# Attention and mixture-of-experts block: rounded queries on ScalarE, norm in three groups, a third score bank, and second-layer sums with features on partitions

### What does this kernel compute?

```python
# x (8,128,256), ctx (8,128,64): keys and values are both ctx, 8 KV heads of 8 features, 32 query heads
def attention(q, k, v):                      # S = 128, D = 8, G = 4
    qh = q.reshape(B, S, KV, G, D).transpose(0, 2, 3, 1, 4)
    kh = k.reshape(B, S, KV, D).transpose(0, 2, 1, 3)
    vh = v.reshape(B, S, KV, D).transpose(0, 2, 1, 3)
    scores = einsum('bkgsd,bktd->bkgst', qh, kh) / sqrt(D)
    out = einsum('bkgst,bktd->bkgsd', softmax(scores), vh)
    return out.transpose(0, 3, 1, 2, 4).reshape(B, S, E)

def ffn(xf):                                 # T = 1024 tokens, 32 routed experts of 128, shared width 256
    s = sigmoid(xf @ Wr.T + br)              # 8 groups of 4; best 4 groups, then best 6 experts
    gate = 2.5 * normalised s of the chosen experts, 0 elsewhere
    moe = sum over e of gate[:, e, None] * (square(relu(xf @ W1[e].T)) @ W2[e].T)
    return square(relu(xf @ Ws1.T)) @ Ws2.T + moe

x = x + attention(layernorm(x), ctx, ctx)
x = x + ffn(layernorm(x))
```

### Which lines change?

The first norm's moments and reciprocal roots are made in three groups (batches 0 and 1, 2 and 3, 4 to 7) instead of two; the statistics of batches 2 to 7 move from one run ahead of the first batch's maxima to places between maxima. The rounded parts of the queries of batches 0 to 2 are all written by ScalarE (`direct_hi`) instead of by VectorE for 0 and 2; the constant rows of `k_pad` are written after the first copies of queries. The second-pass scores use three banks (2, 3, 6) instead of two; the transposed shifts move from bank 6 to bank 4, which the transposed queries use too, and the waits of both follow from that; the next batch's first queries are turned one step earlier. `layer2` takes the weights as the stationary side and 512 columns of activations as the moving side: 12 matmuls an expert, sums with features on partitions. At the end two engines copy the sums to SBUF, TensorE turns them (16 transposes into banks 4 to 7), and the residual is added from there.

```diff
+        ffnT = v_all[:, :, :].rearrange("p (c b) d -> p c (b d)", c=C)
...
+        WEIGHT_BANK = ((2, 3, 6, 2, 3, 6, 2, 3), (6, 2, 3, 6, 2, 3, 6, 3))
...
             def queries(b, p, f):
 
                 if f == 0 and isinstance(b, int) and b < DIRECT:
-                    pe.wait_ge(q_first_ready, b + 1)
+                    pe.wait_ge(q_direct_hi_ready, 2 * (b + 1))
+                    pe.wait_ge(q_first_ready[p], b // 2 + 1)
                 elif f == 0:
                     pe.wait_ge(q_split_ready, b - DIRECT + 1)
-                wait_reuse(pe, t1_copied, FILLS * b + f)
+                wait_reuse(pe, t2_copied, KVH * (b - 1) + f)
                 cols = qsplit[p][:, :, :, :].rearrange("p h t d -> p (h t d)")
                 for g in range(GROUP):
                     at = (GROUP * f + g) * QROWS
@@ -325,11 +329,11 @@
                                      start=True, stop=True)
                 last.then_inc(t1_done, 1)
 
-            def last_use(p, n):
...
-            def turn_shift(b, half):
+            def turn_shift(b, half, more=True):
 
                 pe.wait_ge(shift_ready, KVH * b + half + 1)
-                wait_reuse(pe, t2_copied, KVH * b + half)
+                pe.wait_ge(t1_copied, FILLS * (b + 1) + (half + 1 if more else 0))
                 for g in range(GROUP):
-                    last = pe.matmul(ps[0:SROWS, 6, g * P:(g + 1) * P],
+                    last = pe.matmul(ps[0:SROWS, 4, g * P:(g + 1) * P],
                                      shift_split[:, half, g, :, :].rearrange("p r k -> p (r k)"), ident_r[:, :],
                                      start=True, stop=True)
                 last.then_inc(t2_done, 1)
@@ -359,8 +363,8 @@
                 half, k = divmod(n, KV4)
                 if k == 0:
                     pe.wait_ge(t2_copied, KVH * b + half + 1)
-                wait_reuse(pe, probs_ready, KV * b + n - 1)
-                pe.matmul(ps[:, 2 + n % 2, :], k_pad[p][0:KROWS, half, k, :],
+                wait_reuse(pe, probs_ready, KV * b + last_use(WEIGHT_BANK, p, n) + 1)
+                pe.matmul(ps[:, WEIGHT_BANK[p][n], :], k_pad[p][0:KROWS, half, k, :],
...
+                    if more and n == KV - 3:
+                        queries(b + 1, 1 - p, 0)
                     if n == KV - 2:
-                        if more:
-                            queries(b + 1, 1 - p, 0)
-                        turn_shift(b, 0)
+                        turn_shift(b, 0, more)
                         if back:
...
+            def turn_sums(h):
+
+                pe.wait_ge(ffnT_ready[h], C)
+                for n in range(2 * h, 2 * h + 2):
+                    for m in range(2):
+                        b = 2 * n + m
+                        for c in range(C):
+                            last = pe.transpose(ps[:, 4 + n, (2 * m + c) * P:(2 * m + c + 1) * P],
+                                                ffnT[:, c, b * P:(b + 1) * P], ident)
+                    last.then_inc(yT_done, 1)
...
-                for b in range(B):
-                    for k, (w, a) in enumerate(((w2_hi, act_hi), (w2_hi, act_lo), (w2_lo, act_hi))):
-                        last = pe.matmul(ps[:, b // 2, b % 2 * E_DIM:(b % 2 + 1) * E_DIM], a[p][:, b * P:(b + 1) * P],
-                                         w[p][:, :, :].rearrange("p c d -> p (c d)"),
-                                         start=first and k == 0 and b % 2 == 0, stop=final and k == 2 and b % 2 == 1)
-                    if final and b % 2 == 1:
-                        last.then_inc(sums_done, 1)
+                for h in range(2):
+                    toks = slice(h * HALF, (h + 1) * HALF)
+                    for c in range(C):
+                        for k, (w, a) in enumerate(((w2_hi, act_hi), (w2_hi, act_lo), (w2_lo, act_hi))):
+                            last = pe.matmul(ps[:, 2 * c + h, :], w[p][:, c, :], a[p][:, toks],
+                                             start=first and k == 0, stop=final and k == 2)
+                        if final:
+                            last.then_inc(sums_done, 1)
                 if not final:
                     last.then_inc(l2_done, 1)
...
                 layer2(FINAL, j)
+            for h in range(2):
+                turn_sums(h)
...
-                eng.activation(qT[p][QROWS:KROWS, 1, :, :].rearrange("p g q -> p (g q)"), ps[0:SROWS, 6, :], ACT.Copy) \
+                eng.activation(qT[p][QROWS:KROWS, 1, :, :].rearrange("p g q -> p (g q)"), ps[0:SROWS, 4, :], ACT.Copy) \
                    .then_inc(t2_copied, 1)
...
+            def weights_of(b, p, ns):
 
                 for n in ns:
                     if n % KV4 == 0:
                         wait_reuse(eng, pv_done, KVH * b - 1 + n // KV4)
                     eng.wait_ge(st_done, KV * b + n + 1)
-                    eng.activation(probs[:, n, :], ps[:, 2 + n % 2, :], ACT.Exp, scale=SOFTMAX_SCALE).then_inc(probs_ready, 1)
+                    eng.activation(probs[:, n, :], ps[:, WEIGHT_BANK[p][n], :], ACT.Exp, scale=SOFTMAX_SCALE).then_inc(probs_ready, 1)
...
-            def attention(i, step, late=True, more=True, splits=(), guess=False):
+            def attention(i, step, late=True, more=True, splits=(), guess=False, direct=False):
 
                 b, p = 2 * i + step, step % 2
-                weights_of(b - 1, range(0, 2))
+                if direct:
+                    direct_hi(b + 1, 1 - p, 0)
+                weights_of(b - 1, 1 - p, range(0, 2))
+                if direct:
+                    direct_hi(b + 1, 1 - p, 2)
                 copy_queries(b, p, 1)
                 if late:
                     values_of(b - 2)
-                weights_of(b - 1, range(2, 3))
+                weights_of(b - 1, 1 - p, range(2, 3))
                 copy_shift(b - 1, 1 - p)
-                weights_of(b - 1, range(3, 4))
+                weights_of(b - 1, 1 - p, range(3, 4))
                 if guess:
-                    guess_of(2, 1, slice(0, B // 2))
-                weights_of(b - 1, range(4, 6))
+                    guess_of(3, 1, slice(0, B // 2))
+                weights_of(b - 1, 1 - p, range(4, 5))
                 for n in splits[1:]:
                     q_hi_of(n - 1)
                 if more:
                     copy_queries(b + 1, 1 - p, 0)
-                weights_of(b - 1, range(6, KV))
+                weights_of(b - 1, 1 - p, range(5, KV))
                 for n in splits[-1:]:
                     q_hi_of(n)
...
+            def direct_hi(b, p, term):
+
+                eng.wait_ge(q_norm_ready, b + 1)
+                if b > 1:
+                    eng.wait_ge(t1_done, FILLS * (b - 1))
+                eng.activation(qsplit[p][:, :, term, :], xn[:, b, :].rearrange("p (h d) -> p h d", d=HD),
+                               ACT.Copy).then_inc(q_direct_hi_ready, 1)
+
+            def k_ones(n):
+
+                eng.activation(k_pad[n][QROWS:KROWS, :, :, :], own_shift.unsqueeze(1).unsqueeze(3)
+                               .to_broadcast([SROWS, KVH, KV4, P]), ACT.Copy).then_inc(k_ones_ready, 1)
+
             k_hi_of(0)
             eng.wait_ge(ident_loaded, 16)
             eng.activation(ident_r[:, :], ident, ACT.Copy).then_inc(ident_r_ready, 1)
             k_hi_of(1)
+            direct_hi(0, 0, 0)
+            direct_hi(0, 0, 2)
+            direct_hi(1, 1, 0)
+            copy_queries(0, 0, 0)
+            direct_hi(1, 1, 2)
+            copy_queries(0, 0, 1)
             eng.wait_ge(masks_loaded, 16 * (KV4 + 2))
-            for n in range(2):
-                eng.activation(k_pad[n][QROWS:KROWS, :, :, :], own_shift.unsqueeze(1).unsqueeze(3)
-                               .to_broadcast([SROWS, KVH, KV4, P]), ACT.Copy).then_inc(k_ones_ready, 1)
-            eng.wait_ge(q_norm_ready, 2)
-            for term in (0, 2):
-                eng.activation(qsplit[1][:, :, term, :], xn[:, 1, :].rearrange("p (h d) -> p h d", d=HD),
-                               ACT.Copy).then_inc(q_second_hi_ready, 1)
-            for f in range(FILLS):
-                copy_queries(0, 0, f)
-            guess_of(1, 0, slice(EARLY, B))
-            for n in range(EARLY, len(KEY_PARTS)):
+            k_ones(0)
+            k_hi_of(2)
+            guess_of(1, 0, slice(EARLY, 4))
+            k_ones(1)
+            for n in range(EARLY + 1, len(KEY_PARTS)):
                 k_hi_of(n)
             for j in (-2, -1):
                 w1_hi_of(0, j)
                 w2_hi_of(0, j)
             copy_queries(1, 1, 0)
-            attention(0, 1, late=False, splits=(0,))
+            attention(0, 1, late=False, splits=(0,), direct=True)
+            guess_of(2, 0, slice(4, B))
             attention(1, 0, splits=(1, 2))
...
-            guess_of(3, 1, slice(B // 2, B))
...
+            for h in range(2):
+                eng.wait_ge(sums_done, C * h + 2)
+                eng.activation(ffnT[:, 1, h * HALF:(h + 1) * HALF], ps[:, 2 + h, :], ACT.Copy).then_inc(ffnT_ready[h], 1)
...
-            def split_hi(b, p):
```

(108 more changed lines are left out.)

### What does the profiler show before the change?

How to read it: one execution, slowest core, us unless ns; L and a number is a source line. 1 busy time by engine, 2 the same in 40 slices (tenths; PEclk the granted TensorE clock), 3 DMA queues, 4 the chain that set the end, 5 groups by cost and what they waited for, 6 DMA issues and landing times.

```text
span 301.7 us, 5312 instructions
## 1 busy us (share of the span) xinstructions
PE 283.4 (94%) x1714; PEld 226.4 (75%) x1714; DVE 183.6 (61%) x314; ACT 190.0 (63%) x299; POOL 118.3 (39%) x186
## 2 busy tenths in 40 slices
PE   8498988999998998999999999999999999999795
PEld 6364554556445787789989989989989989989795
DVE  3996976788738795466446446546546546545545
ACT  4475876878784556486566566566566566565730
POOL 3774896556253172253223223223223223220310
PEclk9897999999999999999999999999999999999989
DMA  5910000000012002674533533434533534652003
GB/s 173 242 54 2 1 2 0 2 0 0 0 26 81 0 17 54 192 227 140 171 116 132 169 116 133 173 110 134 169 115 133 167 115 135 206 208 92 23 15 139
DMA packets 16431, 30.07 MB, mean 100 GB/s; under 512 B 2368, under 2 KB 11200, under 8 KB 16288
## 3 DMA queue, kind: packets, MB, share of 16 engines
q1 hardware_dynamic: 16272, 29.69, 30.9%
q10 hardware_dynamic: 144, 0.20, 0.2%
HBM read 28.70 MB, written 1.18 MB: 99 GB/s over the span
## 4 chain that ended last, share of the span: by engine, by line
PE 75%; DVE 11%; issue 4%; ACT 4%; POOL 3%; DMA 1%; ACTq 0%; POOLq 0%; DVEq 0%
PE ps L492 30%; PE ps L475 26%; PE ps L374 5%; PE ps L343 4%; PE ps L363 4%; DVE shift L864 3%; PE ps L324 1%; ACT probs L594 1%; DMA x_all<-x_in 1%; POOL k_pad L1135 1%; PE ps L352 1%; POOL q_lo L1205 1%; PE ps L383 1%; POOL w_lo L1172 1%; PE ps L436 1%
## 5 line engine op out<-in xcount | busy, mean ns | idle before, releaser
L1086 DVE TENSOR_TENSOR act<-probs,gate_bc 128x1024 f32<-128x1024 f32 x30 | 37.2, 1239 | 83.1 <-ACT probs L653 75.5
L492 PE MATMUL ps<-w_hi,act_hi 128*128 128x256 f32 x272 | 77.7, 286 | 2.1 <-DVE act_lo L1091 2.1
L492 PE MATMUL ps<-w_lo,act_hi 128*128 128x256 f32 x272 | 77.5, 285 | 0.0
L492 PE MATMUL ps<-w_hi,act_lo 128*128 128x256 f32 x272 | 77.4, 285 | 0.0
L1091 DVE TENSOR_TENSOR act_lo<-act,act_hi 128x1024 fp32r<-128x1024 f32 x33 | 54.4, 1649 | 3.7 <-ACT act_hi L665 3.7
L492 PEld LDWEIGHTS ps<-w_hi,act_hi 128*128 128x128 f32 x272 | 52.5, 193 | 4.2 <-issue 2.8
L1172 POOL TENSOR_TENSOR w_lo<-w_raw,w_hi 128x256 fp32r<-128x256 f32 x32 | 31.7, 991 | 59.3 <-ACT w_hi L635 59.3
L492 PEld LDWEIGHTS ps<-w_hi,act_lo 128*128 128x128 f32 x272 | 52.5, 193 | 1.2
L1177 POOL TENSOR_TENSOR w_lo<-w_raw,w_hi 128x256 fp32r<-128x256 f32 x34 | 26.9, 792 | 66.8 <-ACT w_hi L640 66.8
L492 PEld LDWEIGHTS ps<-w_lo,act_hi 128*128 128x128 f32 x272 | 52.5, 193 | 0.0
L475 PE MATMUL ps<-xT_hi,w_hi 128*128 128x512 f32 x128 | 50.9, 398 | 0.4 <-POOL w_lo L1172 0.4
(11 more groups left out here) (122 smaller groups left out, 349.9 us busy)
## 6 DMA issues: line engine op xcount, KB each, us to landing
gate_bc<-gate_scratch SPq DMA_DIRECT2D x30, 512.0 KB, 3.6
w_raw<-w_in SPq DMA_DIRECT2D x68, 128.0 KB, 2.1
v_all<-v_in SPq DMA_DIRECT2D x1, 1024.0 KB, 9.8
krep<-gate_scratch SPq DMA_DIRECT2D x2, 512.0 KB, 5.1
out<-x_all SPq DMA_DIRECT2D x4, 256.0 KB, 2.0
x_all<-x_in SPq DMA_DIRECT2D x1, 768.0 KB, 5.3
krep<-krep_in SPq DMA_DIRECT2D x4, 144.0 KB
x_all<-x_in SPq DMA_DIRECT2D x1, 256.0 KB, 3.5
```

The costliest lines, as they stand in the source:

```text
L492: last = pe.matmul(ps[:, b // 2, b % 2 * E_DIM:(b % 2 + 1) * E_DIM], a[p][:, b * P:(b + 1) * P], w[p][:, :, :].rearrange("p c d -> p (c d) ...
L1086: dve.tensor_tensor(act[p][:, :], hid[:, slot, :], gates, ALU.mult).then_inc(act_done, 1)
```

### How long did it take before?

| what | value |
|---|---|
| median of 3 runs (lowest, highest) | 300.78 us (300.45, 303.45) |
| profiled execution, its span | 303.58 us, 301.7 us |
| PE busy | 283.4 us, 94% |
| DVE, ACT, POOL busy | 183.6, 190.0, 118.3 us |
| chain that ended last: PE, DVE, issue, ACT, POOL | 75%, 11%, 4%, 4%, 3% |
| chain, line of `layer2`, line of `layer1` | 30%, 26% |
| eight 128x128 transposes in the chain (at 89.49 us) | 0.88 us |
| copy of a 512-column bank by ACT (`values_of`) | 0.60 us |
| granted PE clock, mean; of 26 to 30 us; of 285 to 288 us | 0.983; 0.56 to 0.59; 0.63 |
| end of the last matmul, end of the span | 298.5, 301.7 us |

### What happened to the run time?

The edit cost 1.7% of the run time.

| kernel | median (lowest to highest), us | ratio to the kernel before, with 95% interval |
|---|---|---|
| before | 300.92 (300.45 to 303.45) | 1 |
| after | 307.13 (306.13 to 307.42) | 1.0174 (1.0127 to 1.022) |

The profiled execution of before took 303.58 us, at the top of its spread. Its mean granted clock of TensorE was 0.983; among the executions of this kernel beside the experiments, those at 0.983 took 301.9 to 303.6 us and those at 0.994 took 300.1 to 300.6 us.

What follows compares the result with a forecast made beforehand. The prediction took TensorE to bound experts and attention loop, waiting for VectorE before 30 us. Terms -2.5 - 1.5 - 2.0 + 2.7 = -3.3 gave about 297.3, less 0.8 for clock: 296.5 us, range 293.0 to 300.0.

Steps and rivals of the forecast that it cites:

- The start: Before 30 us: ScalarE takes both rounded query copies; first scores about 1.3 us earlier, batch 2 another 1.2; -2.5 us.
- 0.8 us less low clock: At 26 to 30 us: the low clock behind an idle TensorE may shrink when batch 2's wait goes; 0.8 us.
- The attention loop: Second-pass scores: third bank recovers about 0.4 us in each of five batches, -2.0, less 0.5 for shifts waiting; -1.5 us.
- The experts: Second layer: twelve wide matmuls take 2.80 us instead of 2.86, 0.06 us an expert, -2.0 us over 34.
- The end: After the last matmul: transposes and four additions take 3.4 us against 0.7 for one addition, +2.7 us.
- the slow case: Shared bank 4 adds 0.6 us wait per batch (+4), third bank gives nothing, end costs 2.7; about 304 us.

### Why was the prediction wrong?

I predicted 296.5 us, 4.3 less than before; the kernel took 307.1, slower by 1.7% (1.3 to 2.2%).

**The main cause.** The change moved ScalarE's two writes of constant rows (1.05 us each) out of its idle time at 6.8 to 8.8 us to a place ahead of its copy of batch 1's transposed queries. ScalarE works in program order, so that copy came at 21.27 instead of 18.35 us, and TensorE's first work for batch 1 idled for it. Put alone into the kernel before, this displacement made it slower by 1.46% (0.64 to 2.29%), 4.4 us of 301 (2.6 us by the medians, 304.73 and 302.11). In the changed kernel, the rows put back alone brought the ratio down from 1.0174 (1.0127 to 1.022) to 1.0083 (1.0043 to 1.0122).

**The second cause.** The change also moved the transposed shifts (the row maxima, turned for the second pass) into the PSUM bank of the transposed queries, to free a third bank for the second-pass scores. By it the transposes of shifts wait for ScalarE's copy of the next batch's queries out of that bank. With this bank part alone undone, the kernel still ran at 1.0118 (1.0064 to 1.0172) of the kernel before: 1.7 us less than the changed kernel by the ratios, with overlapping intervals, and 2.1 by the medians. With the constant rows put back already, undoing it gave 0.9% or 2.7 us, and there the intervals lie apart (1.0043 to 1.0122, and 0.9947 to 1.0038). At the start both causes hang on one instruction: with the shared bank, the transposes of shifts wait 2.83 us for the late copy, and without it the scores of batch 1 wait 2.70 us for the same copy a few matmuls later. With both undone, the rest of the change ran at 0.9993 (0.9947 to 1.0038) of the kernel before.

**The start: -2.5 us, and 0.8 us less low clock.** The forecast let ScalarE take two rounded copies off VectorE, had the first scores 1.3 us earlier and batch 2 another 1.2 us, and hoped for less time at the low clock. This is the step that failed, and with its sign: the first scores came 0.1 us later (12.38 and 12.24 us) and the first matmuls with values 6.4 us later (32.64 and 26.29 us). Three things were wrong with it.
- It counted what VectorE loses and not where ScalarE's work lands. The diff showed the constant rows behind the first copies of queries, and the forecast gave them no term. Their price was 2 x 1.05 us in a stretch where ScalarE feeds TensorE. The rounding of batch 2's queries had no price on ScalarE either: it stands in ScalarE's program ahead of the first exponentials of batch 0 and ahead of the copy of the second half of batch 1's queries, and ScalarE idled 3.30 us in it for VectorE's normalised queries. This was not undone by itself. With the other two parts undone ScalarE still idled 1.98 us there, and the ratio was 0.9993.
- It took 1.3 us off the time to the first transposes. They started at 10.91 instead of 10.68 us. VectorE's subtraction for them, 0.41 us long in the kernel before, took 1.94 us, now that it ran beside GpSimd's 2.08 us of key padding and 0.72 us of remainder. Its end at 10.76 us falls 0.28 us behind GpSimd's end at 10.48, so the earlier start won nothing. The Trainium skill, "SBUF — State Buffer", section "SBUF: two separate sides", says that a VectorE instruction with two SBUF inputs and a GpSimd instruction that reads SBUF take one pair of ports as an exclusive lock, that the one that starts first holds it for its whole length, and that the other fully blocks. The trace agrees on the blocking: the instruction got longer by 1.53 us, and GpSimd went on working for 1.66 us from its start. On the order it does not agree, since GpSimd's remainder started 0.94 us after the subtraction and still ended first. With the constant rows put back, the subtraction took 0.96 us and ended 0.27 us behind the key padding, and GpSimd's remainder took 0.90 us. That the lock is the reason was not tested by itself.
- It expected less time at the low clock. There was more: 0.50 to 0.52 was granted from 12 to 18 us and 0.50 from 22 to 34 us, where the kernel before had 0.50 to 0.67 from 12 to 16 us and 0.56 to 0.59 from 26 to 30 us. The low stretches follow idle time of TensorE (3.84 us ahead of 10.91 us, 2.83 us ahead of 21.98 us). Filling the second gap with ten matmuls of zeros kept the clock at its upper level from 22 to 28 us. The execution had won 1.4 us by the last transposes of tokens ahead of the router (102.64 instead of 104.04 us), lost them to a low clock in the last experts, and gained nothing in the median (307.73 us). Of the 1.4 us only 0.35 were won before the first matmuls with values, as up to there the chain of waits runs through VectorE and ScalarE at either clock.

**The attention loop: -1.5 us.** The forecast gave 0.4 us to the third bank in each of five batches and took 0.1 off for the shared one. The third bank did what it was to do: between 45 and 80 us the weight loads of second-pass scores waited for exponentials 3.6 us in ten waits before, and 0.8 us in two after. But the shared bank took it back: there the transposes of shifts waited 3.1 us in five waits for the copies of queries. Before, then after:

```profile
PEld ps L363 <- ACT probs L594: 3.6, 10, 0.7
```
```profile
PEld ps L367 <- ACT probs L613: 0.8, 2, 0.4
PEld ps L356 <- ACT qT L598: 3.1, 5, 0.8
```

One batch took 63.56 - 55.14 = 8.42 us before and 70.28 - 61.72 = 8.56 after, +0.14 instead of the -0.3 that the forecast gave each batch. From the first to the last of the eight batches, by the transposes of their attention output, it was 92.23 - 33.58 = 58.65 us before and 98.37 - 39.70 = 58.67 after: nothing was won and nothing lost. The forecast had named 0.6 us of this wait in every batch as its strongest way to end slower, and 0.6 us is what five waits measured on the average; but the loss itself lies before the loop.

**The experts: -2.0 us.** Right in mechanism (fewer, wider matmuls for the same columns) and too small. The second layer took 2.75 instead of 2.86 us an expert, 30 x 0.11 = 3.3 us; the last four took 11.66 us together, 0.2 more than 4 x 2.86. So it was 3.1 us, and the wide matmuls are spaced 0.229 us, where the forecast borrowed 0.233 from the first layer.

**The end: +2.7 us.** Right. From the last expert matmul to the end of the span it took 5.7 us instead of 3.2, so +2.5 to 2.6 us. With the second layer's part alone the kernel took 300.22 us, ratio 0.9976 (0.9944 to 1.0008): gain and price nearly cancel.

**The sums.** 300.78 - 3.3 is 297.5 and not 297.3, so the terms gave 296.7 and not 296.5 us. The 304 us of the slow case does not come out of its terms: with the start as forecast they give 302.2 us, and with no gain at the start 305.5 us.

**The balance.** From the kernel with both causes undone (0.9993) to the changed one (1.0174) it is 1.8%, 5.4 us. Taken one after the other, the constant rows are 3.8 us and then the bank part 1.7, or the bank part 2.7 and then the rows 2.7. So the rows weigh more in either order, but by 1.0 us only, and that rests on two ratios whose intervals overlap (1.0118 and 1.0083). In the kernel before, the rows alone were 4.4 us by the ratio and 2.6 by the medians; each of these terms is uncertain by 1 to 2.5 us. The starts of the last transposes of tokens, one execution each, leave out the last experts, where the clock fell in some traces and not in others: 97.90 us before, 104.04 after, 100.88 with the bank part undone, 100.29 with the rows put back, 98.80 with both. They say the same. How much of the loss comes from the lower clock, and how much from ScalarE's wait for batch 2's normalised queries, stays open. The norm groups and the roundings on ScalarE were not run by themselves; they are only bounded by the kernel with the other two parts undone.

### What carries over to other kernels?

When work is moved within an engine's program, price the place it goes to, not only the place it leaves: read in the trace which instruction next follows it on that engine and who waits for that one. Setup work in an engine's idle time was free here. The same 2.1 us of it ahead of a copy that feeds TensorE delayed that copy by 2.6 us and the kernel by 2.6 us in the median. Before two producers share a PSUM bank, list whose copy each reuse will wait for, and where that copy stands in its engine's order.

### What did the runs show of the hardware?

- A VectorE subtraction with two operands in SBUF, 128x256 elements, took 0.41 us with GpSimd idle and 1.94 us beside GpSimd's instructions on SBUF. It ended 0.28 us behind one of them; with the constant rows put back it took 0.96 us and ended 0.27 us behind one.
- With all inputs in place, matmuls of 512 columns were spaced 0.229 us and those of 256 columns 0.119 us. Halving the number of matmuls at the same number of columns gave 4% (2.75 and 2.86 us for 6,144 columns).
- A higher granted clock is worth little where TensorE waits: with 1.00 instead of 0.50 in the windows from 22 to 26 us, TensorE was busy 2.96 instead of 4.00 us, and the matmuls with values began 0.35 us earlier. Where TensorE had its inputs it was worth more: eight matmuls of 512 columns with values took 1.07 instead of 1.94 us.
- The same program, at a mean granted clock of 0.994, took 300.1 to 300.6 us in eleven executions, and at 0.983 it took 301.9 to 303.6 us in sixteen.
